# One ViT encoder block on one core: another order of work in the head, and exponentials ahead of the queries in the middle

### What is the reference?

```python
h = concat([cls, patches @ W.T + b]) + pos_embed          # patches: 768 wide
x = layernorm(h)                                          # (h - mean) / sqrt(var + 1e-5)
q, k, v = x @ W_Q + b_Q, x @ W_K + b_K, x @ W_V + b_V     # 16 heads of 64
a = softmax(where(tril, q @ k.T / sqrt(64), -1e5))
h = h + (a @ v) @ W_O + b_O
Wq = lambda W: clip(round(W / (mean(abs(W)) + 1e-5)), -1, 1)
h = h + relu(layernorm(h) @ Wq(W1).T + b1) @ Wq(W2).T + b2
```

### What does the change do?

The loads are put in another order: `xw[0..2]`, the small inputs, `xw[3..5]`, both slices of `wv`, the first `wqk` pairs, and then the biases. PE multiplies ones by ones eight times before the embedding. The position and bias rows are made by POOL rather than DVE, in one array of 128 partitions, so that one one-hot product takes the place of two. The value weights are split by POOL (`wv_hi` of slice 0, half of each `wv_lo`), ACT and DVE, behind the last slice of `xw`. ACT does the last step of the first normalisation as `scale * h + shift`, and that of the second for three tiles; PE's first two transposes follow the whole embedding. In the middle the exponentials of the first pair come ahead of the next queries, and ACT issues half of the last tile's value transfers. The quantising of `w2` is cut in two, and two of the final additions come before the last two rests of the hidden layer.

```diff
 # SP
             for k in range(KP):
-                if k == KP - 1:
-                    sp.dma_start(pos_sb[:, :], pos).then_inc(ld_small, 16)
...
-                    sp.dma_start(wv_sb[:, 0, :], wv[:, 0, :]).then_inc(ld_wv[0], 16)
                 sp.dma_start(xw_sb[:, k, :], xw[k]).then_inc(ld_xw[k], 16)
-            sp.dma_start(wv_sb[:, 1, :], wv[:, 1, :]).then_inc(ld_wv[1], 16)
+                if k == 2:
+                    sp.dma_start(pos_sb[0:KEYS, :], pos[0:KEYS, :]).then_inc(ld_small, 16)
...
+            for k in range(KD):
+                sp.dma_start(wv_sb[:, k, :], wv[:, k, :]).then_inc(ld_wv[k], 16)
+            sp.dma_start(wqk_sb[:, 0:begin], wqk[:, 0:begin]).then_inc(ld_wqk01, 16)
...
+                for n, copy in enumerate(value_copies(i)):
+                    if i < NT - 1 or n % 2 == 0:
+                        laid_out(sp, i, *copy)
 # POOL
+            pool.tensor_tensor(first_sb[:, :], first_sb[:, :], pos_sb[:, :], ALU.add).then_inc(add_ready, 1)
+            pool.tensor_copy(first[0:SEQ, :], first_sb[:, :]).then_inc(fh_done, 1)
+            pool.tensor_tensor(first[64:ROWS, :], first_sb[:, :], first[0:SEQ, :].bitcast(F32),
+                               ALU.subtract).then_inc(first_ready, 1)
+            pool.tensor_copy(wv_hi[:, 0, :], wv_sb[:, 0, :]).then_inc(wv0_done, 1)
-            for i in range(NT):
-                inverse_root(i, rs0)
+            inverse_root(0, rs0)
+            inverse_root(1, rs0)
+            values_weights_lo(0)           # columns 512: of wv_lo
+            inverse_root(2, rs0)
+            values_weights_lo(1)
+            inverse_root(3, rs0)
+            inverse_root(4, rs0)
 # ACT
             for k in range(KP):
-                if k == KP - 1:
-                    values_weights_hi(0)
                 act.wait_ge(ld_xw[k], 16)
                 act.activation(xw_hi[:, k, :], xw_sb[:, k, :], ACT.Copy).then_inc(xwh_done, 1)
-            values_weights_hi(1)
+            def normalised(i, h, rt, shift):
...
+                act.activation(xn[0:n, t, :], h[0:n, t, :], ACT.Identity, bias=shift[0:n, t:t + 1],
+                               scale=rt[0:n, t:t + 1]).then_inc(xn_done, 1)
+            embedded(0)
+            embedded(1)
+            act.activation(wv_hi[:, 1, :], wv_sb[:, 1, :], ACT.Copy).then_inc(wv1_done, 1)
+            normalised0(0)
+            normalised0(1)
+            transposed_hi(act, 0)
+            embedded(2)
...
+            transposed_hi(act, 4)
+            values_out(2)
             sum_of_magnitudes(0)
...
+                if j == 0:
+                    exponentials(j, 0)
+                    exponentials(j, 1)
                 if j < PAIRS - 1:
                     for c in range(2):
                         queries(j + 1, c)
...
+                if j == 0:
+                    for n, copy in enumerate(value_copies(NT - 1)):
+                        if n % 2:
+                            laid_out(act, NT - 1, *copy)
 # DVE
             for k in range(KP):
-                if k == KP - 1:
...
-                    values_weights_lo(0)
                 dve.wait_ge(xwh_done, k + 1)
                 dve.tensor_tensor(xw_lo[:, k, :], ...)
-            values_weights_lo(1)
-                dve.tensor_scalar(xn[0:n, t, :], h[0:n, t, :], mv[0:n, t, 0:1], w,
-                                  ALU.subtract, ALU.mult).then_inc(xn_done, 1)
+                    dve.tensor_scalar(shift[0:n, t:t + 1], mv[0:n, t, 0:1], w, -1.0,
+                                      ALU.mult, ALU.mult).then_inc(shift_ready, 1)
+            together(variance0(0))
+            together(variance0(1))
+            together(refine0(0), refine0(1))
+            together(variance0(2))
+            values_weights_lo(0)           # columns 0:512 of wv_lo
+            transposed_lo(0)
+            transposed_lo(1)
+            values_weights_lo(1)
...
 # PE
+            pe.wait_ge(ones_ready, 1)
+            for _ in range(WARM):          # WARM = 8
+                mm(B[7][:, 0:128], ones[:, :], ones[:, :], start=True, stop=True)
...
-                mm(B[i][0:n, 0:DIM], onehot[:, t:t + n], first_hi[:, :], start=False, stop=False)
-                mm(B[i][0:n, 0:DIM], onehot[:, t:t + n], first_lo[:, :], start=False, stop=True).then_inc(emb_done, 1)
-                if i >= 3:
-                    transposes(i - 3)
+                mm(B[i][0:n, 0:DIM], onehot[:, t:t + n], first[:, :], start=False, stop=True).then_inc(emb_done, 1)
+            transposes(0)
+            transposes(1)
```

More of the change, by code:

```diff
@@ L60 @@
 EARLY = 4
+WARM = 8
 RELUS = 3
@@ L133, in vit_block @@
         ident = sb("ident", [128, 128])
-        first_hi, first_lo = sb("first_hi", [SEQ, DIM], F32R), sb("first_lo", [SEQ, DIM], F32R)
-        onehot, PT = overlay(("onehot", [SEQ, TOKENS], F32R), ("PT", [128, 2, BLOCKS * SEQ], F32))
+        first = sb("first", [128, DIM], F32R)
+        onehot, PT = overlay(("onehot", [128, TOKENS], F32R), ("PT", [128, 2, BLOCKS * SEQ], F32))
         mask = sb("mask", [128, SEQ])
@@ L153, in vit_block @@
         rt0, rt1 = sb("rt0", [128, NT]), sb("rt1", [128, NT])
+        shift0, shift1 = sb("shift0", [128, NT]), sb("shift1", [128, NT])
         xn_hi, xn_lo = sb("xn_hi", [128, KD, TOKENS], F32R), sb("xn_lo", [128, KD, TOKENS], F32R)
@@ L176, in vit_block @@
         S_BANK, T_BANK, Z_BANK, J_BANK = B[0:2], B[2:4], B[4:6], B[6:8]
-        V_BANK = [B[2 + n % 4] for n in range(2 * NT)]
+        V_BANK = [(B[5], B[2], B[3], B[4])[n % 4] for n in range(2 * NT)]
         TOTAL = B[0][:, 40:42]
@@ L189, in vit_block @@
         ld_wqk, ld_wo, ld_w1, ld_w2 = (sem(f"ld_{n}") for n in ("wqk", "wo", "w1", "w2"))
-        filled = sem("filled")
+        filled, onehot_hi = sem("filled"), sem("onehot_hi")
         consts_ready, mask_ready = sem("consts_ready"), sem("mask_ready")
@@ L200, in vit_block @@
         pow_done, nt_a, rstd_ready = sem("pow_done"), sem("nt_a"), sem("rstd_ready")
-        xn_done = sem("xn_done")
+        shift_ready, xn_done, xn_late = sem("shift_ready"), sem("xn_done"), sem("xn_late")
         xt_done = sem("xt_done")
         xh_done, xn_ready = sem("xh_done"), sem("xn_ready")
-        wvh_done, wv_ready = sem("wvh_done"), sem("wv_ready")
+        wv0_done, wv1_done, wva_ready, wvb_ready = (sem(n) for n in ("wv0_done", "wv1_done", "wva_ready", "wvb_ready"))
         wqh_done, wq_ready = sem("wqh_done"), sem("wq_ready")
@@ L232, in image_pairs, with laid_out @@
             return a[:, j * TOKENS:(j + 1) * TOKENS].rearrange("p (k c) -> p k c", k=4)[:, :, 2 * part * SEQ:2 * (part + 1) * SEQ]
+        def laid_out(queue, i, m, key, row, rows_of):
+            at = 64 * (m // 2 % 2) + key
+            queue.wait_ge(v_ready, 2 * i + 2)
+            queue.dma_start(Vc[at:at + rows_of, m // 4 * 2 + m % 2, :],
+                            Vt[row:row + rows_of, i, :]).then_inc(vc_ready, 16)
         @block.sync
@@ L271, in _ @@
             pool.memset(onehot[:, :].bitcast(F32), 0.0).then_inc(filled, 1)
+            pool.memset(first[:, :].bitcast(F32), 0.0).then_inc(filled, 1)
             pool.memset(ident[:, :], 0.0).then_inc(filled, 1)
@@ L274, in _ @@
             pool.memset(power[:, :], -0.5).then_inc(filled, 1)
-            pool.wait_ge(filled, 4)
+            pool.wait_ge(filled, 5)
             pool.affine_select(out=onehot[:, :], in_=onehot[:, :].bitcast(F32), compare_op=ALU.not_equal, fill=1.0, base=0,
+                               pattern=[[0, IMAGES], [-1, SEQ]], channel_multiplier=1).then_inc(onehot_hi, 1)
+            pool.wait_ge(onehot_hi, 1)
+            pool.affine_select(out=onehot[:, :], in_=onehot[:, :].bitcast(F32), compare_op=ALU.not_equal, fill=1.0, base=-64,
                                pattern=[[0, IMAGES], [-1, SEQ]], channel_multiplier=1).then_inc(consts_ready, 1)
@@ L281, in _ @@
                                pattern=[[-1, SEQ]], channel_multiplier=1).then_inc(consts_ready, 1)
+            pool.wait_ge(ld_small, 64)
+            pool.tensor_tensor(first_sb[:, :], first_sb[:, :], pos_sb[:, :], ALU.add).then_inc(add_ready, 1)
+            pool.wait_ge(add_ready, 1)
+            pool.tensor_copy(first[0:SEQ, :], first_sb[:, :]).then_inc(fh_done, 1)
+            pool.wait_ge(fh_done, 1)
+            pool.tensor_tensor(first[64:ROWS, :], first_sb[:, :], first[0:SEQ, :].bitcast(F32),
+                               ALU.subtract).then_inc(first_ready, 1)
             def inverse_root(i, rs):
@@ L287, in inverse_root, with values_weights_lo @@
                 pool.tensor_tensor(rs[0:n, t:t + 1], ve[0:n, t:t + 1], power[0:n, :], ALU.pow).then_inc(pow_done, 1)
-            for i in range(NT):
-                inverse_root(i, rs0)
+            pool.wait_ge(first_ready, 1)
+            pool.wait_ge(ld_wv[0], 16)
+            pool.tensor_copy(wv_hi[:, 0, :], wv_sb[:, 0, :]).then_inc(wv0_done, 1)
+            def values_weights_lo(k):
+                pool.wait_ge((wv0_done, wv1_done)[k], 1)
```

(147 more changed lines are left out.)

35 lines of the change are left out of this document (8 added, 27 removed).

### Where does the old version spend its time?

How to read it: one execution, slowest core, us unless ns; L and a number is a source line. 1 busy time by engine, 2 the same in 40 slices (tenths; PEclk the granted TensorE clock), 3 DMA queues, 4 the chain that set the end, 5 groups by cost and what they waited for, 6 DMA issues and landing times.

```text
span 128.4 us, 4183 instructions
## 1 busy us (share of the span) xinstructions
PE 114.4 (89%) x1726; PEld 105.5 (82%) x1726; DVE 81.5 (63%) x205; ACT 64.7 (50%) x138; POOL 64.0 (50%) x91
## 2 busy tenths in 40 slices
PE   0499599999799969599999999999999996999990
PEld 0499577778786869499999999998999995999980
DVE  0369786991098579667767687878217988107372
ACT  3462823559812534347566665744330139667640
POOL 7000014499200970969999999547101238698000
PEclk9999999999999999999999999999999999999999
DMA  4999999924344444200000000000000000000006
GB/s 128 298 362 379 433 430 435 387 72 106 72 117 98 83 105 88 65 8 3 5 5 5 0 5 5 0 5 5 3 5 0 0 0 5 0 0 0 5 0 189
DMA packets 3982, 12.55 MB, mean 98 GB/s; under 512 B 915, under 2 KB 1581, under 8 KB 3452
## 3 DMA queue, kind: packets, MB, share of 16 engines
q1 hardware_dynamic: 3964, 12.29, 28.8%
HBM read 9.25 MB, written 0.61 MB: 77 GB/s over the span
## 4 chain that ended last, share of the span: by engine, by line
PE 65%; DMA 9%; ACT 8%; SPq 8%; DVE 5%; issue 2%; POOL 1%; DVEq 0%
PE bank L799 15%; PE bank L878 10%; PE bank L741 8%; DMA wv_sb<-in_wv 7%; PE bank L857 7%; PE bank L936 7%; SPq L260 6%; PE bank L922 5%; PE bank L827 4%; PE bank L841 3%; PE bank L716 3%; ACT below L400 3%; DMA Vc<-Vt 2%; PE bank L725 2%; SPq L243 2%
## 5 line engine op out<-in xcount | busy, mean ns | idle before, releaser
L287 POOL TENSOR_TENSOR rs<-ve,power 128x1 f32<-128x1 f32 (+1 forms) x10 | 6.3, 634 | 32.7 <-DVE ve L528 32.7
L799 PE MATMUL bank<-xn_hi,wqk_hi 128*128 128x296 f32 x64 | 20.4, 318 | 0.7 <-ACT qk L423 0.7
L320 POOL TENSOR_TENSOR SM<-SM,top 128x296 f32<-128x296 f32 x16 | 11.6, 746 | 15.6 <-DVE top L632 15.1
L799 PE MATMUL bank<-xn_lo,wqk_hi 128*128 128x296 f32 x64 | 19.2, 299 | 0.0
L799 PE MATMUL bank<-xn_hi,wqk_lo 128*128 128x296 f32 x64 | 19.1, 298 | 0.0
L716 PE MATMUL bank<-xw_hi 128*128 128x256 f32 (+1 forms) x30 | 7.5, 347 | 6.5 <-ACT xw_hi L388 5.0
L799 PEld LDWEIGHTS bank<-xn_hi,wqk_hi 128*128 128x128 f32 x64 | 12.0, 188 | 1.4 <-ACT qk L423 0.9
L423 ACT ACTIVATE qk<-bank,cols 128x296 f32<-128x296 f32 x16 | 8.0, 512 | 10.1 <-PE bank L799 10.1
L741 PE MATMUL bank<-wv_split,xn_hi 128*128 128x512 f32 (+1 forms) x40 | 12.9, 404 | 0.0
L429 ACT ACTIVATE z_hi<-bank,cols 128x296 fp32r<-128x296 f32 x16 | 7.3, 505 | 10.2 <-PE bank L857 10.2
L325 POOL TENSOR_TENSOR probs<-probs,rinv 128x296 f32<-128x296 f32 x16 | 10.8, 692 | 3.0 <-DVE rinv L643 3.0
(11 more groups left out here) (87 smaller groups left out, 335.1 us busy)
## 6 DMA issues: line engine op xcount, KB each, us to landing
xw_sb<-in_xw SPq DMA_DIRECT2D x6, 424.0 KB, 6.3
w_sb<-in_w SPq DMA_DIRECT2D x2, 1024.0 KB, 12.2
Vc<-Vt SPq DMA_DIRECT2D x13, 128.0 KB
wqk_sb<-in_wqk SPq DMA_DIRECT2D x1, 1536.0 KB, 16.1
wv_sb<-in_wv SPq DMA_DIRECT2D x2, 512.0 KB, 9.1
wo_sb<-in_wo SPq DMA_DIRECT2D x1, 1024.0 KB, 18.1
wqk_sb<-in_wqk SPq DMA_DIRECT2D x1, 512.0 KB, 9.3
out<-late SPq DMA_DIRECT2D x4, 128.0 KB, 1.8
```

Source lines behind the costliest of these rows:

```text
L320: pool.tensor_tensor(d, d, each(top[:, h, :]), ALU.subtract).then_inc(sub_ready, 1)
L799: last = mm(J_BANK[half][:, 0:HALF], a[:, w], b[:, k, tok], start=(m == 0), stop=(m == len(terms) - 1))
```

### How long did it take before?

| what | before |
|---|---|
| median of 3 (lowest, highest) | 129.2 us (128.92, 129.53) |
| the profiled execution, its time / its span | 130.19 us / 128.4 us |
| busy PE / DVE / ACT / POOL | 114.4 / 81.5 / 64.7 / 64.0 us |
| PE idle ahead of the first matmul, for `xw_hi` | 5.0 us |
| PE idle for `xw_lo` / `Vc<-Vt` / `xn` / `KT` (in `qk`) / `QT` (in `qk`) | 1.6 / 1.5 / 1.1 / 1.0 / 0.7 us |
| SP issuing transfers from L260, on the chain that ended last | 5.8% of the span |

### Did it help?

The kernel now needs 2.2% more time.

| what | before | after |
|---|---|---|
| median (lowest, highest), 4 executions each | 129.1 us (128.92, 129.53) | 132.6 us (130.88, 133.74) |
| ratio after / before, 95% interval | | 1.0222 [1.0121, 1.0323] |
| the profiled execution, its time / its span | 130.19 / 128.4 us | 133.74 / 131.9 us |
| busy PE / DVE / ACT / POOL | 114.4 / 81.5 / 64.7 / 64.0 us | 116.9 / 83.0 / 67.5 / 72.5 us |
| last `xw_lo` written | 16.18 us | 14.48 us |

Medians are over all executions; the ratios leave disturbed executions out (of the changed kernel the profiled one, 133.74 us), so that a median and its ratio need not agree. The forecast was 124.0 us; the kernel became slower, by 1.2% to 3.2%.

The account below looks back on a forecast made before the run. The prediction took PE to bound the kernel, busy 114.4 of 128.4 us. From 129.2 us it took 4.5 us for the head and 0.8 us for the middle: 123.9, called 124.0 us, range 121.9 to 127.2 us.

Parts of the forecast that it names:

- the first value product would come 4.5 us earlier: Head: the first product with the value weights, at 23.10 us before, should start near 18.6 us.
- I expect that to last: After the head: the 4.5 us lead stays, since ACT's sums of magnitudes and value copies, which release the queries, move up too.
- its terms for the head: Head: last xw_lo about 3.2 us earlier, about 0.2 us saved a tile, against about 1 us of waiting; 4.5 us claimed.
- PE bounds the kernel, and only its waits and its work count: Whole kernel: PE is busy 114.4 of 128.4 us, so the change pays only by taking away PE's waits or work.
- The last `xw_lo` at about 13 us: Head, inputs loaded first: about 13 us rather than 16.2, some 1.0 us for wv's bytes and 2.2 us for its splitting.
- The first four slices keep up with the loads: Start of the head: eight matmuls on ones fill PE's idle time until 4.98 us, so these slices should follow the loads.
- A one-hot product less saves 0.2 us a tile: Embedding in the head: a single one-hot product in place of two saves about 0.2 us a tile.
- About 1 us of waiting for the chain at the first transposes: Right behind the embedding: PE meets the transposes and waits about 1 us for the chain DVE, POOL, DVE, ACT.
- The middle gains 0.8 us: Middle: of the 1.5 us wait for the value rows 0.8 us is gained, since ACT pays for issuing six transfers.
- The way to the other side: ACT's five normalisations and six issues delay queries and first softmax beyond the head's gain: 130.5 us; slower by over 0.5%: 0.06.

### Why was the prediction wrong?

**Main cause.** In the new head DVE's program refines the scale of each of the last two tiles only behind the `xn_lo` (the rest of the normalised and transposed tile) of the tile ahead of it; before the change it did so ahead of that `xn_lo`. Each tile then pays a round DVE, ACT, PE, ACT, DVE of 3.6 us, for about half of which PE waits. In all PE waited 1.29 + 0.92 + 1.78 + 1.45 = 5.4 us for the first normalisation's results ahead of its transposes; before the change it waited 1.1 us for normalised tiles in the whole kernel. With only these refinements moved ahead, the kernel measured 1.0013 [0.9969, 1.0056] of before instead of 1.0222 [1.0121, 1.0323]: 2.1 points, about 2.7 us. POOL made the round longer: its splitting of the `wqk` pairs held a DVE step of 128x1 elements for 1.21 us instead of 0.16, and with the splitting held back alone the kernel measured 1.0067 [1.0026, 1.0109]. Both repairs gave 0.9957 [0.9909, 1.0006]; whether the two gains overlap or add is not settled. Together they need not be all that the new head costs: the middle and the tail alone, on the old head, measured 0.9906 [0.9853, 0.9959] of before, so the new head loses some 4.1 us, good to about 1.5 us, of which some 0.5%, within the noise, is left with both repairs.

**The step that failed.** The prediction said that the first value product would come 4.5 us earlier and that "I expect that to last". It came 1.6 us earlier, and 14.4 us later PE's first projection started 3.57 us behind; ACT's sums of magnitudes, which were to move up with it, began at 32.30 us instead of 28.73. The prediction priced the normalisation once, as a wait of about 1 us at the first transposes, and then let the later tiles follow at PE's pace; PE waited for it 1.29 us there and 4.15 us more at the three tiles behind. Before the change, PE embedded a tile in 1.33 us and put the transposes of the first two tiles between and behind the last two tiles, so that the embedding covered the normalisation of the tiles ahead. The change shortens the embedding to 0.82 us a tile and puts it ahead of all transposes, so most of the normalisation lies open; and DVE had little room, being busy from 17.4 to 29 us before the change with only two longer breaks, of 0.43 and 0.92 us. The new order of DVE's program (`xn_lo` of tile 2, refinement of tile 3, `xn_lo` of tile 3, refinement of tile 4) stands in the whole diff, behind the lines shown of it, and the prediction does not follow it tile by tile. Its sum has a fault of its own besides: its terms for the head, 3.2 us for the loads and five times 0.2 us for the one-hot products less 1 us of waiting, make 3.2 us, and nothing accounts for the other 1.3 us of the 4.5.

**Point by point.**

- PE bounds the kernel, and only its waits and its work count: right, and it tells against the change. PE's first projection started 3.57 us later.
- The last `xw_lo` at about 13 us: 14.48 us in the profiled execution. The four last took 5.94 us together, 1.49 us each on average against 1.04 us for the first two; POOL's position rows ran beside them from 8.39 to 11.78 us and its `wv_hi` from 12.30 us. The last of them began 0.30 us behind that `wv_hi` and took 1.87 us. With `wv_hi` on ACT it took 1.03 us, and also with `wv_hi` on POOL in an execution in which DVE had begun first; in these two the last `xw_lo` was written at 12.89 and 12.98 us. So moving the splitting off DVE's path put POOL's share of it in the way, in some executions.
- The first four slices keep up with the loads once PE has multiplied the ones: right. The first five matmuls took 1.05 us rather than 1.43, and the embedding waited for `xw_lo` 1.3 us in all.
- A one-hot product less saves 0.2 us a tile: too little. A tile took 0.82 us rather than 1.33, as PE's steps around the one-hot products of 37 rows had come at 0.21 us, and now, with 128 rows, come at 0.12.
- About 1 us of waiting for the chain at the first transposes: too little. PE waited 1.29 us ahead of them and 0.44 us behind, and the first value product came 21.23 - 18.56 = 2.7 us behind the embedding. A 128x1 step on DVE stood 1.23 us there while POOL made half of `wv_lo`.
- The middle gains 0.8 us, with ACT paying for six transfers: right in direction. From the projection to the first attended sum the change gained 1.6 us, and the middle and the tail alone gained about 1.2 us. ACT issued two transfers, not six: the last tile has five, and ACT takes every second one (1.22 us from 48.48 us on).
- The way to the other side, ACT held up by its five normalisations and six transfers: not what happened. With the first normalisation put back on DVE the time stayed at 1.0226 of before, and with ACT issuing the transfers over the old head the kernel was faster.

**What stays open.** Even repaired, the new head is not shown to be faster than the old one (0.9957 and 0.9976 of before, with a middle and tail that alone measured 0.9906). In the profiled execution with both repairs PE still waited 1.31, 0.92 and 0.33 us for normalised tiles, and the projection came 18.1 us behind the last `xw_lo`, in the old head 15.9 us. What a head with another share of work would give was not tried.

The Trainium skill, on the page "SBUF — State Buffer", section "SBUF: two separate sides", says that a DVE operation with two SBUF inputs and a GpSimd operation that reads SBUF take one port pair in turn, each for its whole instruction, and that the one that starts first gets it. The trace agrees: the DVE step began 0.07 us behind POOL's and ended with it (25.80 + 1.21 = 27.01 us, 25.73 + 1.27 = 27.00 us), while `xn_lo`, which reads one operand from PSUM, took 0.42 us at 21.30 us under a like operation of POOL. It agrees the other way round too: where DVE's last `xw_lo` had begun 0.12 us ahead of POOL's copy, the copy took 1.80 us instead of 1.27.

### What carries over to other kernels?

When a change speeds up the stage that hid a chain of small steps across engines, price that chain for every tile (here 1 us was forecast once and PE waited 5.4 us in all), in the order of the engine's own program, and not once: the wait returns with each tile. In an in-order program, put a step whose inputs are ready ahead of one that waits for a round through other engines. Short DVE steps on such a chain should not lie beside long POOL operations, since a step of 0.16 us took 1.21 us here, up to the end of POOL's.

### What did the runs show of the hardware?

PE's granted clock fell to half, 1.2 GHz, for a stretch of the head in some executions. Windows of PE in the run that refines tiles 3 and 4 first (window and its length in us, busy us and matmuls, granted clock, DMA share, GB/s):

```profile
20.00:22.00 2.00, 1.51 (x8) 1.00 1.00 424
22.00:24.00 2.00, 1.53 (x4) 0.51 0.95 399
24.00:26.00 2.00, 1.85 (x6) 0.50 0.70 297
26.00:28.00 2.00, 2.00 (x7) 0.50 0.05 15
28.00:30.00 2.00, 2.00 (x10) 0.79 0.30 66
```

Before that PE had ended the embedding at 18.4 us and waited 1.30 and 0.44 us around its first transposes. At half clock the 512-column products follow at 0.43 us rather than 0.23. It does not explain the loss: the changed kernel's executions with a mean granted clock of 1.000 and 0.999 took 132.49 and 133.74 us, those with 0.984 and 0.983 took 130.88 and 132.71 us. Elsewhere it goes with a larger loss: with the middle and the tail alone on the old head, the clock stood at 0.50 from 18 to 28 us, behind a wait of 1.74 us for the last `xw_lo`, and that execution took 133.56 us, where four others of the same kernel, at 0.996 to 1.000 in the mean, took 128.4 to 129.0 us.

PE also paused for 0.3 us without a wait that the profile shows, in the changed kernel's profiled execution once inside a projection and once inside the scores. The first of them:

```profile
71.37 0.29 PE L896 MATMUL bank<-xn_lo,wqk_hi 128*128 128x296 f32 x1 [0.31 <-issue]
```

What these pauses are, no run tells.

Matmuls of few rows among full ones came at longer steps: before, with one-hot operands of 37 partitions among those of 128, four steps in a row were 0.21 to 0.22 us; after, with all operands on 128 partitions, each matmul began 0.12 us behind the last. PE's first matmuls were slow without a lower granted clock in the trace: before, those of the first slice came 0.21 us apart from 6.21 us on, after, behind the ones, 0.12 us apart from 6.15 us on, and the granted clock reads 1.00 in both stretches.
